# Another order of channels in the gathered copy of a two-layer convolution block

## The chip, the cores and the metric

The kernel runs on eight cores of one Trainium2 chip. Each core computes its own eight images of the batch of 64; the cores exchange nothing. A time is the device time of the slowest core, in microseconds. Differences are told against the kernel before, run on the same chip.

## The reference

The input x is 64 images of 64 channels of 112 x 112 numbers (f32). `_gn` is a group norm over 32 groups of two channels.

```python
def _spiral_offsets(c_in, a_max, t):        # c_in 64, a_max 3, t 8
    for c in range(c_in):
        if 0 <= c < c_in / 2:
            ac = math.floor(2 * a_max / c_in * c)
        else:
            ac = math.floor(2 * a_max - 2 * a_max / c_in * c)
        angle = c * 2 * math.pi / t
        dh, dw = round(ac * math.cos(angle)), round(ac * math.sin(angle))
...
# layer 0: every channel of the normed x is read at its own offset (dh, dw), zero outside; then a 64 x 64 product
x = x + _L0_conv_ref(_gn(x), L0_conv_weight, L0_conv_bias, L0_conv_offsets)
# layer 1: a 64 x 64 product with eight weights a row
x = x + _L1_conv_ref(_gn(x), L1_conv_weights)
```

By this formula `ac` is 0 for channels 0 to 10 and 54 to 63: these are read unmoved. The 43 channels 11 to 53 are moved.

## The kernel before

A core takes its images two at a time. Such a pair fills the 128 rows (partitions) of a tile of `pairs`: rows 0 to 63 (`LOW`) are the channels of one image, rows 64 to 127 (`HIGH`) those of the other. There are four pairs (n = 0 to 3) and three buffers. A pair is loaded in seven chunks of 1792 columns (896 KB), and a chunk is two groups of 896.

Layer 0 needs the moved channels at other places of the plane. For these there is a second copy, `shifted`, in seven tiles, one for each chunk. GpSimd fills a tile with one indirect transfer, called a gather here: each of the 128 rows has an index in `index`, and from there 1792 numbers (7168 bytes) are fetched from x in HBM. The index is the row's channel times the plane, plus its offset, plus the other image's distance (`to_other`: the halves of `shifted` are swapped against those of `pairs`). A channel that is not moved gets an index out of bounds (`SKIPPED`), and nothing is fetched for it. VectorE then overwrites, in `edge`, what lies outside the image with the mean (`row_mask`, `col_mask`), and TensorE adds two products: `w0_plain` with `pairs` (`layer0`, L748 and L749) and `w0_swapped` with `shifted` (`from_shifted`, L703 and L704). VectorE (L617) or ACT (L415) evacuates a group back into `pairs`. Layer 1 (L723, L724) follows a pair later, between the groups of the next pair's layer 0, and SyncE stores its groups.

These waits set the order:
- SyncE's queue loads pair 0 at once, pair 1 when the first gather of pair 0 has landed, pair 2 when its last has landed, and pair 3 chunk by chunk as pair 0's stores free the buffer.
- GpSimd's gathers of pair n wait for one chunk of that pair's own load (`GATHER_AFTER`: chunk 4, 5, 4, 4), then each for the two groups of layer 0 of pair n - 1 that read the same tile of `shifted`.
- VectorE does its work in program order: at the start the index, the matrices and the masks, then the statistics of pair 0 (28 pieces, L515); later the statistics of the next pair between the evacuations.
- ACT issues the transfers of the channels' offsets (L432), evacuates and squares.

```python
for j in range(CHUNKS):
    if n > 0:
        pool.wait_ge(l0_filled, (n - 1) * GROUPS + (j + 1) * CHUNK_GROUPS)
    nc.gpsimd.indirect_dma_start(
        shifted[j][:], None, x_elements,
        bass.IndirectOffsetOnAxis(ap=index[:, n, j:j + 1], axis=0),
        bounds_check=SHARE + 2 * HALO - 1, oob_is_err=False).then_inc(gathered[j], 16)
```

Of the kernel before, what the change touches and what calls it, by code (L numbers as in the profile page):

```python
# [66 lines left out]

IDENTITY, SAME_GROUP, FIRST_TAP = 0, P, 2 * P
# [11 lines left out]
def build(nc, x, offsets, parameters, out):  # L80
# [10 lines left out]
    with ExitStack() as ctx:  # L91
# [11 lines left out]
        group_mean = sb("group_mean", [P, C])  # L103
        group_share = sb("group_share", [P, C])
# [19 lines left out]
        offs = sb("offs", [P, 2], i32)  # L124
        offs_f = sb("offs_f", [P, 2])
        flat_shift = sb("flat_shift", [P, 1])
        unmoved = sb("unmoved", [P, 1])
# [13 lines left out]
        params_loaded, offsets_loaded = sem("params_loaded"), sem("offsets_loaded")  # L141
        matrices_ready, w1_spread, w1_placed = sem("matrices_ready"), sem("w1_spread"), sem("w1_placed")
# [220 lines left out]
        def _(pool):  # L363
            nc.gpsimd.iota(start[:], [[CHUNK, CHUNKS]], base=HALO, channel_multiplier=PLANE).then_inc(starts_ready, 1)
# [22 lines left out]
        def _(act):  # L387
# [43 lines left out]
            for rows in (LOW, HIGH):  # L431
                act.dma_start(offs[rows, :], channel_offsets).then_inc(offsets_loaded, 16)  # L432
# [37 lines left out]
        def _(dve):  # L470
# [10 lines left out]

            V.memset(to_other[LOW, :], float(C * PLANE))
            V.memset(to_other[HIGH, :], -float(C * PLANE))
            V.memset(x1_sums[:, :, 1, SQUARES:], 0.0)
            dve.wait_ge(offsets_loaded, 32)
            then(V.tensor_copy(offs_f[:], offs[:]))
            then(V.scalar_tensor_tensor(flat_shift[:], offs_f[:, 0:1], float(W), offs_f[:, 1:2], ALU.mult, ALU.add))
            then(V.tensor_scalar(unmoved[:], flat_shift[:], 0.0, None, ALU.is_equal))
            then(V.scalar_tensor_tensor(gather_shift[:], unmoved[:], SKIPPED, flat_shift[:], ALU.mult, ALU.add))
            then(V.tensor_tensor(gather_shift[:], gather_shift[:], to_other[:], ALU.add))  # L490
            dve.wait_ge(starts_ready, 1)
# [6 lines left out]
            V.tensor_scalar(group_mean[:], params[:, SAME_GROUP:SAME_GROUP + P:HALVES], 1 / HALVES, None, ALU.mult)  # L498
            V.tensor_scalar(group_share[:], params[:, SAME_GROUP:SAME_GROUP + P:HALVES], 1 / (HALVES * PLANE), None,
                            ALU.mult).then_inc(matrices_ready, 1)  # L500
            for side in range(2):
                for k in range(PAD):


                    past, op = ((0.0, ALU.is_lt), (float(PAD - 1), ALU.is_gt))[side]
                    V.tensor_scalar(row_mask[:, side, k:k + 1], offs_f[:, 0:1], float(k), past, ALU.add, op)
                    V.tensor_scalar(col_mask[:, side, k:k + 1], offs_f[:, 1:2], float(k), past, ALU.add, op)
            w0_rows = params[:, W0_ROW:W0_ROW + C]
            then(V.tensor_scalar(w0_unmoved[:], w0_rows, unmoved[:], None, ALU.mult))
            then(V.tensor_tensor(w0_moved[:], w0_rows, w0_unmoved[:], ALU.subtract))  # L510
# [176 lines left out]
        def _(pe):  # L687
# [86 lines left out]
            def x_group_stats(n):  # L774
                number = x_chain(n)
                pe.wait_ge(moments_ready, number + 1)
                wait_turn(pe, ("stats", number))
                bank = stats_bank("stats", number)
                for rows in (LOW, HIGH):
                    ins = nc.tensor.matmul(bank[rows, PLAIN_STATS:PLAIN_STATS + 3], group_mean[rows, :],  # L780
                                           moments[rows, :], start=True, stop=True)
                ins.then_inc(plain_stats, 1)
                pe.wait_ge(plain_stats, number + 1)
                for rows, others in ((LOW, HIGH), (HIGH, LOW)):
                    ins = nc.tensor.matmul(bank[others, SWAPPED_STATS:SWAPPED_STATS + 3], group_mean[rows, :],
                                           moments[rows, :], start=True, stop=True)
                ins.then_inc(stats_ready, 1)
# [133 lines left out]
```

## Time and profile before

| | us |
|---|---|
| three runs | 248.74, 256.02, 246.91 |
| their median | 248.74 |
| the profiled execution, time | 248.16 |
| its span on the slowest core (core 4) | 246.4 |
| TensorE busy | 163.0 |
| VectorE busy | 159.4 |
| ACT busy | 111.9 |
| GpSimd busy | 41.6 |

The span is the time from the first to the last instruction of the slowest core; the 1.8 us beside it are what lies around the program. All rows below are of that core. Busy time is a share over stages that differ, so a stretch is read by its own rows.

### The profile page before, as it was taken

To read this page: it belongs to the slowest core of one execution; us is meant where nothing else is said; L and a number is where in the kernel's file an instruction comes from. 1 tells how busy PE (TensorE), PEld (TensorE's weight loads), DVE (VectorE), ACT (ScalarE), POOL (GpSimd) and SP (SyncE) were. 2 spreads that over 40 slices of the span, in tenths; PEclk is the share of its full clock that TensorE was granted. 3 is DMA by queue.
4 is the path that set the end of the run, shared out by engine and by line. 5 is a ranking of instruction groups with operands and counts; after the bars stand their busy time and mean duration, and the time that the engine had idled before them with its cause. 6 is when DMAs were issued, how large, how long until landed. Compare 5 with 4: busy or idle time off the path is not lost.

```text
span 246.4 us, 3941 instructions; the slowest of 8 cores (237.8 to 246.4 us)
## 1 busy us (share of the span) xinstructions
PE 163.0 (66%) x1508; PEld 80.9 (33%) x1508; DVE 159.4 (65%) x388; ACT 111.9 (45%) x145; POOL 41.6 (17%) x48
## 2 busy tenths in 40 slices
PE   0030049997105668996999998575999999689200
PEld 0020025542002224341545643142646544236100
DVE  3978752747984269999738779936387787427300
ACT  2020001994700138577757795465144666546300
POOL 8933700000640011121110001611000000000000
PEclk9999999999955999999999999979799999899955
DMA  5999999994999997598999998999997468597996
GB/s 82 286 320 347 305 311 327 336 325 190 308 299 331 317 337 252 208 305 296 266 312 345 303 321 249 318 310 316 304 345 249 165 151 248 202 257 251 308 332 197
DMA packets 13267, 69.15 MB, mean 281 GB/s; under 512 B 3032, under 2 KB 3160, under 8 KB 13248
## 3 DMA queue, kind: packets, MB, share of 16 engines
q1 hardware_dynamic: 9056, 51.63, 66.2%
q0 software_dynamic: 4032, 17.27, 21.6%
q8 instruction: 12, 0.20, 0.3%
q14 instruction: 7, 0.06, 0.1%
q10 hardware_dynamic: 160, 0.00, 0.0%
HBM read 51.63 MB, written 25.69 MB: 314 GB/s over the span
## 4 chain that ended last, share of the span: by engine, by line
DMA 40%; PE 33%; DVE 8%; issue 4%; ACT 3%; SPq 2%; POOL 2%; another core or an unknown queue 1%; POOLq 0%
DMA shifted<-in_x,index 20%; DMA pairs<-in_x 14%; PE slot L748 10%; PE l_slot L723 10%; PE slot L703 9%; DMA out<-pairs 6%; DVE pairs L617 4%; DVE bn L515 2%; POOL shifted L381 2%; ACT pairs L408 2%; PE slot L723 2%; SPq L319 1%; ACT square_out L397 1%; PE l_slot L724 1%
## 5 line engine op out<-in xcount | busy, mean ns | idle before, releaser
L748 PE MATMUL slot<-pairs,w_plain 64*64 64x448 f32 x200 | 89.0, 573 | 8.2 <-DVE pairs L617 6.7
L749 PE MATMUL slot<-pairs,w_plain 64*64 64x448 f32 x200 | 89.1, 574 | 0.0
L703 PE MATMUL slot<-shifted,w_swapped 64*64 64x448 f32 x200 | 86.3, 556 | 3.1 <-remote 3.0
L704 PE MATMUL slot<-shifted,w_swapped 64*64 64x448 f32 x200 | 86.8, 558 | 0.0
L723 PE MATMUL l_slot<-pairs,w_scaled 64*64 64x448 f32 x200 | 79.1, 568 | 0.7 <-ACT pairs L408 0.7
L724 PE MATMUL l_slot<-pairs,w_scaled 64*64 64x448 f32 x200 | 79.0, 568 | 0.0
L515 DVE BATCH_NORM_STATS2 bn<-pairs 128x6 f32<-128x448 f32 x112 | 61.8, 612 | 5.7 <-DMA pairs<-in_x 5.7
L397 ACT ACTIVATE square_out<-pairs,shift_guess 128x1792 bf16<-128x1792 f32 (+1 forms) x32 | 51.2, 1599 | 25.2 <-DVE pairs L617 24.2
L617 DVE TENSOR_SCALAR_CACHE_REDUCE pairs<-slot,bias 128x896 f32<-128x896 f32 x39 | 44.7, 1145 | 26.0 <-PE slot L704 25.8
L381 POOL DMA_INDIRECT shifted<-in_x,index x28 | 28.0, 998 | 128.0 <-PE slot L704 58.2
L408 ACT ACTIVATE pairs<-l_slot,bias 128x896 f32<-128x896 f32 x39 | 37.8, 994 | 13.7 <-PE l_slot L724 13.7
L748 PEld LDWEIGHTS slot<-pairs,w_plain 64*64 64x64 f32 x200 | 24.9, 139 | 38.5 <-DVE pairs L617 20.4
L723 PEld LDWEIGHTS l_slot<-pairs,w_scaled 64*64 64x64 f32 x200 | 25.2, 139 | 17.7 <-issue 9.8
L703 PEld LDWEIGHTS slot<-shifted,w_swapped 64*64 64x64 f32 x200 | 23.6, 135 | 20.9 <-issue 17.0
L749 PEld LDWEIGHTS slot<-pairs,w_plain 64*64 64x64 f32 x200 | 24.9, 139 | 0.0
L724 PEld LDWEIGHTS l_slot<-pairs,w_scaled 64*64 64x64 f32 x200 | 24.8, 139 | 0.0
L415 ACT ACTIVATE pairs<-slot,bias 128x896 f32<-128x896 f32 x11 | 11.1, 1005 | 28.1 <-PE slot L704 23.1
L704 PEld LDWEIGHTS slot<-shifted,w_swapped 64*64 64x64 f32 x200 | 23.7, 135 | 0.0
L780 PE MATMUL l_slot<-moments,group_mean 64*64 64x3 f32 x16 | 1.3, 223 | 26.6 <-issue 14.9
L610 DVE COPY_PREDICATED shifted<-col_mask,x_stats 128x96 f32<-128x96 int32 x28 | 8.3, 297 | 11.8 <-DMA shifted<-in_x,index 11.4
L623 DVE TENSOR_SCALAR pairs<-l_slot,bias 128x896 f32<-128x896 f32 x11 | 12.7, 1150 | 4.4 <-PE l_slot L724 4.4
L425 ACT ACTIVATE x_small<-x_small 128x2 f32<-128x2 f32 x4 | 0.8, 203 | 25.5 <-DVE x_small L541 25.5
(97 smaller groups left out, 163.5 us busy)
## 6 DMA issues: line engine op xcount, KB each, us to landing
pairs<-in_x SPq DMA_DIRECT2D x28, 896.0 KB, 17.0
out<-pairs SPq DMA_DIRECT2D x28, 448.0 KB, 6.6
out<-pairs SPq DMA_DIRECT2D x12, 896.0 KB, 7.4
out<-pairs SPq DMA_DIRECT2D x8, 224.0 KB, 4.8
shifted<-in_x,index POOLq DMA_INDIRECT x28, 24.4
params<-in_parameters SPq DMA_DIRECT2D x2, 119.5 KB, 3.5
offs<-in_offsets ACTq DMA_DIRECT2D x2, 0.5 KB, 2.6
```

Of the source, the lines that this page charges most:

```text
L381: nc.gpsimd.indirect_dma_start(shifted[j][:], None, x_elements, bass.IndirectOffsetOnAxis(ap=index[:, n, j:j + 1], axis=0), bounds_check=S ...
L397: nc.scalar.activation(square_out[:, 0:(end - first) * GROUP], pair(n)[:, first * GROUP:end * GROUP], ACT.Square, bias=shift_guess[:, n % ...
L408: nc.scalar.activation(pieces_of(pair(n), g), l1_slot_of(t), ACT.Identity, bias=bias1[:, n % 2, side:side + 1]).then_inc(l1_evacuated, 1)
L515: return V.bn_stats(bn[:, k, :], pair(n)[:, k * PIECE:(k + 1) * PIECE])
L617: V.tensor_scalar(pieces_of(pair(n), g), slot_of(t), bias0[:, n % 2, :], None, ALU.add, ALU.add, accum_out=x1_sums[:, n % 2, 0, g:g + 1]). ...
L623: V.tensor_scalar(pieces_of(pair(n), g), l1_slot_of(t), bias1[:, n % 2, 1:2], None, ALU.add).then_inc(l1_added, 1)
L703: nc.tensor.matmul(into[HIGH, :], weight[LOW, :], piece[LOW, :], start=False, stop=True)
L704: ins = nc.tensor.matmul(into[LOW, :], weight[HIGH, :], piece[HIGH, :], start=False, stop=True)
L723: nc.tensor.matmul(into[to_low, :], weight[LOW, :], piece[LOW, :], start=True, stop=True)
L724: ins = nc.tensor.matmul(into[to_high, :], weight[HIGH, :], piece[HIGH, :], start=True, stop=True)
L748: nc.tensor.matmul(into[LOW, :], weight[LOW, :], piece[LOW, :], start=True, stop=False)
L749: ins = nc.tensor.matmul(into[HIGH, :], weight[HIGH, :], piece[HIGH, :], start=True, stop=False)
```

## The change

The rows of `shifted` get another order. Within each 32 rows, row r held channel r (of the 32); now it holds channel 8 x (r mod 4) + (r div 4), so that four neighbouring rows hold four channels eight apart, and neighbouring channels lie four rows apart. What is multiplied with `shifted` follows: the offsets are loaded twice (`offs[:, 0]` in the channels' order, `offs[:, 1]` in the new one), the weights of layer 0 a second time (`w0_spread`), and the matrix for the swapped statistics gets its columns in the new order (`spread_mean`). VectorE works out each row's channel from the row's number.

```diff
+QUADRANT, SPREAD = 32, 8
+SPREAD_STEP = QUADRANT // SPREAD
...
-        offs = sb("offs", [P, 2], i32)
...
+        offs = sb("offs", [P, 2, 2], i32)
...
-            nc.gpsimd.iota(start[:], [[CHUNK, CHUNKS]], base=HALO, channel_multiplier=PLANE).then_inc(starts_ready, 1)
+            nc.gpsimd.iota(row[:], [[0, 1]], base=0, channel_multiplier=1).then_inc(starts_ready, 1)
+            nc.gpsimd.iota(start[:], [[CHUNK, CHUNKS]], base=HALO, channel_multiplier=0).then_inc(starts_ready, 1)
...
             for rows in (LOW, HIGH):
-                act.dma_start(offs[rows, :], channel_offsets).then_inc(offsets_loaded, 16)
+                act.dma_start(offs[rows, 0, :], channel_offsets).then_inc(offsets_loaded, 16)
+            for quadrant in range(P // QUADRANT):
+                rows = slice(quadrant * QUADRANT, (quadrant + 1) * QUADRANT)
+                channels = slice(quadrant * QUADRANT % C, quadrant * QUADRANT % C + QUADRANT)
+                act.dma_start(offs[rows, 1, :], channel_offsets[channels, :].rearrange("(b e) d -> e b d", e=SPREAD)) \
+                    .then_inc(offsets_loaded, 16)
+            for quadrant in range(P // QUADRANT):
+                rows = slice(quadrant * QUADRANT, (quadrant + 1) * QUADRANT)
+                channels = slice(quadrant * QUADRANT % C, quadrant * QUADRANT % C + QUADRANT)
+                act.dma_start(w0_spread[rows, :], channel_parameters[channels, W0_ROW:W0_ROW + C]
+                              .rearrange("(b e) d -> e b d", e=SPREAD)).then_inc(w0_spread_loaded, 16)
...
-            dve.wait_ge(offsets_loaded, 32)
+
+            dve.wait_ge(starts_ready, 1)
+            V.tensor_scalar(row_parts[:, 0:1], row[:], SPREAD_STEP - 1, None, ALU.bitwise_and)
+            V.tensor_scalar(row_parts[:, 1:2], row[:], P - QUADRANT, None, ALU.bitwise_and)
+            then(V.tensor_scalar(row_parts[:, 2:3], row[:], QUADRANT - SPREAD_STEP, None, ALU.bitwise_and))
+            then(V.scalar_tensor_tensor(row_channel[:, 0:1], row_parts[:, 0:1], float(SPREAD), row_parts[:, 1:2],
+                                        ALU.mult, ALU.add))
+            then(V.scalar_tensor_tensor(row_channel[:, 1:2], row_parts[:, 2:3], 1 / SPREAD_STEP, row_channel[:, 0:1],
+                                        ALU.mult, ALU.add))
+            then(V.scalar_tensor_tensor(to_other[:], row_channel[:, 1:2], float(PLANE), to_other[:],
+                                        ALU.mult, ALU.add))
+            dve.wait_ge(offsets_loaded, 96)
             then(V.tensor_copy(offs_f[:], offs[:]))
...
+            V.tensor_scalar(spread_mean[:].rearrange("p (q e b) -> p q e b", q=C // QUADRANT, e=SPREAD),
+                            params[:, SAME_GROUP:SAME_GROUP + P:HALVES]
+                            .rearrange("p (q b e) -> p q e b", q=C // QUADRANT, e=SPREAD),
+                            1 / HALVES, None, ALU.mult)
...
-            then(V.tensor_scalar(w0_unmoved[:], w0_rows, unmoved[:], None, ALU.mult))
-            then(V.tensor_tensor(w0_moved[:], w0_rows, w0_unmoved[:], ALU.subtract))
...
+            V.tensor_scalar(w0_unmoved[:], params[:, W0_ROW:W0_ROW + C], unmoved[:, 0:1], None, ALU.mult)
+            dve.wait_ge(w0_spread_loaded, 64)
+            then(V.tensor_scalar(w0_moved[:], w0_spread[:], unmoved[:, 1:2], None, ALU.mult))
+            then(V.tensor_tensor(w0_moved[:], w0_spread[:], w0_moved[:], ALU.subtract))
...
-                    ins = nc.tensor.matmul(bank[others, SWAPPED_STATS:SWAPPED_STATS + 3], group_mean[rows, :],
+                    ins = nc.tensor.matmul(bank[others, SWAPPED_STATS:SWAPPED_STATS + 3], spread_mean[rows, :],
```

At the program's start ACT's row of instructions is this before (`offs` are the offsets, `w_blocks` the weights of layer 1, `w_spread` is `w0_spread`):

```order
L432 DMA offs<-in_offsets 64x2 x2
L434 ACT_TABLE_LOAD
L434 ACTIVATE w_blocks<-slot 128x64 [waits w1_placed]
L425 ACT_TABLE_LOAD
L425 ACTIVATE x_small<-x_small 128x2 [waits variance_ready]
```

and this after:

```order
L445 DMA offs<-in_offsets 64x2 x2
L449 DMA offs<-in_offsets 32x1x2 x4
L454 DMA w_spread<-in_parameters 32x1x64 x4
L457 ACT_TABLE_LOAD
L457 ACTIVATE w_blocks<-slot 128x64 [waits w1_placed]
L438 ACT_TABLE_LOAD
L438 ACTIVATE x_small<-x_small 128x2 [waits variance_ready]
```

Eight transfers stand between the first two and the table load. On VectorE, from the offsets' conversion (CAST) on, this is the row before the index is made:

```order
L484 MEMSET x_sums 128x2x6
L486 CAST offs_f<-offs 128x2 [waits offsets_loaded]
L487 SCALAR_TENSOR_TENSOR flat_shift<-offs_f 128x1 [waits dve_step]
L488 TENSOR_SCALAR unmoved<-flat_shift 128x1 [waits dve_step]
L489 SCALAR_TENSOR_TENSOR gather_shift<-unmoved,flat_shift 128x1 [waits dve_step]
L490 TENSOR_TENSOR gather_shift<-gather_shift,to_other 128x1 [waits dve_step]
```

and after the change:

```order
L508 MEMSET x_sums 128x2x6
L511 TENSOR_SCALAR row_parts<-row 128x1 [waits starts_ready]
L512 TENSOR_SCALAR row_parts<-row 128x1
L513 TENSOR_SCALAR row_parts<-row 128x1
L514 SCALAR_TENSOR_TENSOR row_channel<-row_parts 128x1 [waits dve_step]
L516 SCALAR_TENSOR_TENSOR row_channel<-row_parts,row_channel 128x1 [waits dve_step]
L518 SCALAR_TENSOR_TENSOR to_other<-row_channel,to_other 128x1 [waits dve_step]
L521 CAST offs_f<-offs 128x4 [waits offsets_loaded,dve_step]
L522 SCALAR_TENSOR_TENSOR flat_shift<-offs_f 128x2 [waits dve_step]
```

Six steps on row numbers stand ahead of the wait for the offsets. Later on VectorE, between the masks and the first statistics (BN_STATS), there is now a wait for the second set of weights:

```order
L547 TENSOR_SCALAR col_mask<-offs_f 128x1
L548 TENSOR_SCALAR w_unmoved<-params,unmoved 128x64
L550 TENSOR_SCALAR w_moved<-w_spread,unmoved 128x64 [waits w0_spread_loaded]
L551 TENSOR_TENSOR w_moved<-w_spread,w_moved 128x64 [waits dve_step]
L556 BN_STATS bn<-pairs 128x6 [waits x_loaded0_0,dve_step]
```

Before, the two weight steps read `params` alone and had no such wait. In the loops over pairs the order of all engines is as before.

## Rows read from the trace of the kernel before

**Rows 1.** The page's first line.

```profile
span 246.4 us, 3941 instructions; the slowest of 8 cores (237.8 to 246.4 us)
```

**Rows 2.** The page: chain that ended last, share of the span by line.

```profile
DMA shifted<-in_x,index 20%; DMA pairs<-in_x 14%; PE slot L748 10%; PE l_slot L723 10%; PE slot L703 9%; DMA out<-pairs 6%; DVE pairs L617 4%; DVE bn L515 2%; POOL shifted L381 2%; ACT pairs L408 2%; PE slot L723 2%; SPq L319 1%; ACT square_out L397 1%; PE l_slot L724 1%
```

**Rows 3.** The page: gathers' queue (packets, MB, share); loads (KB, us to landing).

```profile
q0 software_dynamic: 4032, 17.27, 21.6%
...
pairs<-in_x SPq DMA_DIRECT2D x28, 896.0 KB, 17.0
```

**Rows 4.** Stretches: length, busy time per engine (instructions), clock, DMA share, GB/s.

```profile
45.00:52.00 7.00, 7.00 (x80) 3.64 (x78) 4.77 (x10) 6.83 (x11) 0.00 (x0) 1.00 0.99 332
...
55.00:59.00 4.00, 2.59 (x28) 0.89 (x22) 2.58 (x6) 2.23 (x4) 0.00 (x0) 1.00 0.55 214
59.00:63.00 4.00, 3.79 (x27) 1.04 (x20) 3.97 (x9) 1.56 (x5) 0.04 (x1) 1.00 0.66 226
...
92.00:95.00 3.00, 1.99 (x28) 1.21 (x24) 2.73 (x11) 2.24 (x3) 1.29 (x2) 1.00 0.75 261
95.00:99.00 4.00, 3.97 (x43) 1.97 (x36) 3.48 (x8) 2.76 (x4) 0.00 (x0) 1.00 0.67 224
99.00:104.00 5.00, 4.41 (x48) 1.84 (x45) 4.86 (x10) 3.67 (x4) 0.99 (x1) 1.00 0.52 183
...
112.00:120.00 8.00, 5.96 (x68) 2.69 (x60) 6.33 (x18) 5.84 (x9) 0.99 (x1) 1.00 0.86 264
...
150.00:154.00 4.00, 4.00 (x44) 1.58 (x40) 4.00 (x9) 1.14 (x1) 0.99 (x1) 1.00 0.82 213
190.00:200.00 10.00, 10.00 (x104) 5.11 (x102) 8.07 (x14) 5.55 (x6) 0.00 (x0) 1.00 0.56 176
```

The columns of busy time are PE, PEld, DVE, ACT and POOL.

**Rows 5.** DMA queues from 45 to 52 us: packets, MB, share of 16 engines.

```profile
q1 hardware_dynamic: 309, 1.96, 83.7%
q0 software_dynamic: 62, 0.34, 14.4%
```

**Rows 6.** The chain in order of time, two of its steps: start, length, what.

```profile
29.02 24.75 DMA shifted<-in_x,index
...
66.85 25.26 DMA shifted<-in_x,index
```

**Rows 7.** GpSimd in order of time, 55 to 75 us: start, length, what [idle before].

```profile
62.96 0.99 POOL L381 DMA_INDIRECT shifted<-in_x,index  x1 [31.66 <-PE slot L704]
```

**Rows 8.** SyncE in order of time, 55 to 66 us.

```profile
58.64 4.58 SPq L319 DMA_DIRECT2D pairs<-in_x  x7
```

**Rows 9.** VectorE's work on `shifted`: idle before it until (us, times).

```profile
  DMA shifted<-in_x,index: 12.8, 6
```

**Rows 10.** All engines in order of time, the start of the program.

```profile
0.72 1.20 ACTq L432 DMA_DIRECT2D offs<-in_offsets  x2
...
4.48 2.63 DVE L486 CAST offs_f<-offs 128x2 f32<-128x2 int32 x1 [3.41 <-DMA offs<-in_offsets]
...
10.46 0.23 DVE L510 TENSOR_TENSOR w_moved<-params,w_unmoved 128x64 f32<-128x64 f32 x1
10.72 4.31 DVE L515 BATCH_NORM_STATS2 bn<-pairs 128x6 f32<-128x448 f32 x8
...
22.34 1.19 POOL L381 DMA_INDIRECT shifted<-in_x,index  x1 [8.06 <-issue]
...
29.98 0.91 DVE L519 BATCH_NORM_AGGREGATE moments<-bn 128x2 f32<-128x168 f32 x1
30.32 0.99 POOL L381 DMA_INDIRECT shifted<-in_x,index  x1 [0.30 <-issue]
```

**Rows 11.** VectorE's waits from 10 to 30 us: in all, times, longest.

```profile
DVE bn L515 <- DMA pairs<-in_x: 3.9, 5, 1.6
```

**Rows 12.** VectorE's waits for gathers from 40 to 63 us.

```profile
DVE shifted L610 <- DMA shifted<-in_x,index: 3.2, 2, 2.8
...
DVE shifted L606 <- DMA shifted<-in_x,index: 1.4, 1, 1.4
```

More of the change, by code:

```diff
@@ L103, in build @@
         group_mean = sb("group_mean", [P, C])
+        spread_mean = sb("spread_mean", [P, C])
+        w0_spread = sb("w0_spread", [P, C])
         group_share = sb("group_share", [P, C])
@@ L123, in build @@
         x1_small = sb("x1_small", [P, 6])
-        offs = sb("offs", [P, 2], i32)
-        offs_f = sb("offs_f", [P, 2])
-        flat_shift = sb("flat_shift", [P, 1])
-        unmoved = sb("unmoved", [P, 1])
+        offs = sb("offs", [P, 2, 2], i32)
+        offs_f = sb("offs_f", [P, 2, 2])
+        flat_shift = sb("flat_shift", [P, 2])
+        unmoved = sb("unmoved", [P, 2])
+        row = sb("row", [P, 1], i32)
+        row_parts = sb("row_parts", [P, 3], i32)
+        row_channel = sb("row_channel", [P, 2])
         to_other = sb("to_other", [P, 1])
@@ L141, in build @@
         params_loaded, offsets_loaded = sem("params_loaded"), sem("offsets_loaded")
+        w0_spread_loaded = sem("w0_spread_loaded")
         matrices_ready, w1_spread, w1_placed = sem("matrices_ready"), sem("w1_spread"), sem("w1_placed")
@@ L484, in _ @@
             V.memset(x1_sums[:, :, 1, SQUARES:], 0.0)
-            dve.wait_ge(offsets_loaded, 32)
+            dve.wait_ge(starts_ready, 1)
[9 more added lines that the diff above has]
+            dve.wait_ge(offsets_loaded, 96)
             then(V.tensor_copy(offs_f[:], offs[:]))
-            then(V.scalar_tensor_tensor(flat_shift[:], offs_f[:, 0:1], float(W), offs_f[:, 1:2], ALU.mult, ALU.add))
+            then(V.scalar_tensor_tensor(flat_shift[:], offs_f[:, :, 0], float(W), offs_f[:, :, 1], ALU.mult, ALU.add))
             then(V.tensor_scalar(unmoved[:], flat_shift[:], 0.0, None, ALU.is_equal))
-            then(V.scalar_tensor_tensor(gather_shift[:], unmoved[:], SKIPPED, flat_shift[:], ALU.mult, ALU.add))
+            then(V.scalar_tensor_tensor(gather_shift[:], unmoved[:, 1:2], SKIPPED, flat_shift[:, 1:2],
+                                        ALU.mult, ALU.add))
             then(V.tensor_tensor(gather_shift[:], gather_shift[:], to_other[:], ALU.add))
-            dve.wait_ge(starts_ready, 1)
+            dve.wait_ge(starts_ready, 2)
             for n in range(PAIRS):
@@ L505, in _ @@
                     past, op = ((0.0, ALU.is_lt), (float(PAD - 1), ALU.is_gt))[side]
-                    V.tensor_scalar(row_mask[:, side, k:k + 1], offs_f[:, 0:1], float(k), past, ALU.add, op)
-                    V.tensor_scalar(col_mask[:, side, k:k + 1], offs_f[:, 1:2], float(k), past, ALU.add, op)
-            w0_rows = params[:, W0_ROW:W0_ROW + C]
-            then(V.tensor_scalar(w0_unmoved[:], w0_rows, unmoved[:], None, ALU.mult))
-            then(V.tensor_tensor(w0_moved[:], w0_rows, w0_unmoved[:], ALU.subtract))
+                    V.tensor_scalar(row_mask[:, side, k:k + 1], offs_f[:, 1, 0:1], float(k), past, ALU.add, op)
+                    V.tensor_scalar(col_mask[:, side, k:k + 1], offs_f[:, 1, 1:2], float(k), past, ALU.add, op)
+            V.tensor_scalar(w0_unmoved[:], params[:, W0_ROW:W0_ROW + C], unmoved[:, 0:1], None, ALU.mult)
+            dve.wait_ge(w0_spread_loaded, 64)
+            then(V.tensor_scalar(w0_moved[:], w0_spread[:], unmoved[:, 1:2], None, ALU.mult))
+            then(V.tensor_tensor(w0_moved[:], w0_spread[:], w0_moved[:], ALU.subtract))
             def piece_stats(n, k):
```

## The prediction, made before the change was run

> **What bounds the kernel now.** I read the page first for the span [rows 1] and the chain of work that ended last [rows 2]. That chain runs for 20% of the span through gathers into the shifted copy and for 14% through loads, more than through TensorE's layer 0. Then I read the queues [rows 3]: q0, the gathers' queue, has 17.27 MB, which is 28 gathers of 86 rows of 7168 bytes. So 86 of 128 rows are fetched and 42, whose channel is not moved, are skipped. By the reference's formula the moved channels are 11 to 53, 43 in a row, twice.
>
> The table of stretches [rows 4] is the view that matters. With all transfers under way the DMA engines are fully busy and carry 332 GB/s (45 to 52 us). Two stretches fall short though much is still to be moved: 55 to 63 us (DMA share 0.55 and 0.66, 214 and 226 GB/s) and 92 to 104 us (0.75, 0.67, 0.52; 261, 224, 183 GB/s). Each follows a batch of seven gathers, and in each some engines have run out of work while others still have some. How that comes about is in the two queue rows of 45 to 52 us [rows 5]: the last of the first seven gathers was issued at 30.32 us [rows 10], yet here the gathers' queue holds 14.4% of the 16 engines, some 2.3 engines' worth, and the loads 83.7%. Were every engine still dividing its time between the two queues, the shares would be near each other. So a few engines have most of the remaining gather rows, and a gather has landed only when its slowest engine is done.
>
> What waits for that: the chain in order of time has two gather steps of 24.75 and 25.26 us [rows 6]. The second pair's gathers start at 62.96 us [rows 7], after the lagging loads of that pair (GpSimd waits for its chunk 5; the row names TensorE, but that wait asks of it only the first two groups, which ran some 20 us before), and the third pair's loads start at 58.64 us [rows 8], when the first pair's last gather has landed. VectorE, which fixes the edges of a gathered chunk before TensorE may read it, waits 12.8 us in all for gathers [rows 9].
>
> **The change part by part.** *The order of the rows.* Four neighbouring rows of the shifted copy now hold four channels that lie eight apart, not four neighbours. The moved channels are one run, so before the change some groups of four rows have four rows to fetch and some none; afterwards each has two or three. Counted over 32 groups of four rows: 86 rows are 2.7 a group on average, at most 4 before and 3 after. Bytes, number of transfers and skipped rows stay. If an engine's share is made of such neighbouring rows, the engines now finish a gather nearly together. I cost this by stretches: what was moved in a thin stretch would take, at the 332 GB/s of the full one:
> - 55 to 63 us: 4 x 214 + 4 x 226 = 1760 KB, 5.3 us in place of 8: -2.7 us.
> - 92 to 104 us: 3 x 261 + 4 x 224 + 5 x 183 = 2594 KB, 7.8 us in place of 12: -4.2 us.
> - 112 to 120 us (264 GB/s) and 150 to 154 us (213 GB/s): 2112 and 852 KB, 6.4 and 2.6 us: -1.6 and -1.4 us. These lie between transfers that wait for evacuations and stores as well, so I take half: -1.5 us, bounds 0 and -3.0.
> - 190 to 200 us (176 GB/s): TensorE is busy 10.00 of 10.00 us, so DMA is not what is late: 0. The last 16 us are stores: 0.
>
> The bounds of the first two: 0, if VectorE is what is late there (below), and for all of it together the 12.8 us that VectorE waits for gathers [rows 9], plus the 1.4 us of 150 to 154 us: -14.2 us.
>
> The Trainium skill has a rule for which rows an engine gets. Its page "DMA: Bandwidth & Descriptors", section "The descriptor swizzle", gives an engine four neighbouring partitions and the four that lie 32 further on. By that the busiest engines fetch 8 rows of a gather now and 6 afterwards, against a mean of 5.4. The queue rows [rows 5] agree in that a few engines lag, but do not show which. By the rule alone, with 8 rows of a load beside each gather, the two gather steps [rows 6] would shrink by 2/16, 6.3 us, and the time, with the 1.5 us above, would be 240.4 us.
>
> *The matmuls, masks and weights.* TensorE's instructions are the same in number and shape. The swapped weights are loaded in the rows' order, and one matrix more (the group mean with its columns in that order) is made at the start. Nothing in the four loops over pairs changes, so nothing to pay there.
>
> *The start.* ACT issues ten transfers in place of two. Two took 1.20 us [rows 10], so 0.60 each: the offsets are all issued by 0.72 + 6 x 0.60 = 4.3 us, the weight rows by 6.7 us. VectorE waits for six offset transfers in place of two at the conversion (now at 4.48 us), and for four weight transfers ahead of the subtraction (now at 10.46 us). Queued behind both waits are the statistics of the first pair (28 from 10.72 us), behind those the first pair's weights, TensorE's first layer 0 and ACT's first evacuations. The six new small steps on row numbers stand ahead of the offsets' wait, in time that is idle. The nearest row of a small transfer is the present offsets': the second issue ends at 1.92 us and the conversion starts at 4.48 us, 2.6 us; on that the last offsets are there at 6.9 us and the weights at 9.3 us. The conversion, the index and the masks take 6.0 us from 4.48 to 10.46 us, partly under GpSimd's clearing, so the statistics start at about 13 us, 2.4 us late. The cover: they wait 3.9 us for loads up to the last chunk [rows 11], and the indices, ready at about 11 us, are first used at 22.34 us [rows 10]. So 0. Without cover the price is one to one, and the far bound is a landing like that of a large load, 17.0 us [rows 3]; it makes a rival below. Lower bound 0, since nothing at the start is taken away. ACT's first table load moves behind its issues, to about 7 us, far ahead of its use.
>
> **The sum.** The profiled execution has a span of 246.4 us and took 248.16 us; the median of the three runs is 248.74 us, 0.6 us more, so they stand for the same kernel. -2.7 - 4.2 - 1.5 + 0 = -8.4 us; 248.16 - 8.4 = **239.8 us**.
>
> **What is late next.** After 63 us the second pair's statistics on VectorE, after 104 us its evacuations (both busy nearly throughout, rows 4); from 190 us TensorE; at the end the stores. I take these to move forward with the gathers that release them.
>
> **The rivals.**
> - *VectorE takes the place of the gathers.* In the thin stretches it is often full: 3.97 of 4.00 us at 59 to 63, 4.86 of 5.00 at 99 to 104, 4.00 of 4.00 at 150 to 154 [rows 4]. If it is what is late there, only the other parts shorten: 55 to 59 us (856 KB, 2.6 in place of 4, -1.4) and 92 to 99 us (1679 KB, 5.1 in place of 7, -1.9). That gives 248.16 - 3.3 = 244.9 us. Against it: its work there was held up by gathers before, so it is crowded because it started late.
> - *All of the gather waits go*, and 150 to 154 us fills up: 248.16 - 14.2 = 234.0 us. Against it: the bytes are the same, and elsewhere DMA is full already.
> - *The start comes late (slower).* The weight rows, issued until 6.7 us among the first loads, land like these, 17.0 us later [rows 3], at 23.7 us. The statistics, 28 at 0.54 us (4.31 for eight), then end at 39.3 us with 0.5 us for the weights' steps, not at 29.98 [rows 10]: 9.3 us late. The waits for gathers in the first pair's layer 0, 3.2 + 1.4 us [rows 12], swallow 4.6 of it, and if VectorE's crowding then eats the later gains the time is 248.16 + 4.7 = 252.9 us. It decides from a landing after 10.46 + 3.9 = 14.4 us on. Against it: the transfers are small, and the present ones are quick. The Trainium skill has a rule that speaks for it ("DMA: Bandwidth & Descriptors", section "Why a DMA increments its semaphore by 16 and not by 1"): a transfer's engines are limited by its outermost dimension, here 8, so these would go to eight engines only. No row here shows such a transfer.
> - *The change doesn't do what it says:* engines don't get neighbouring rows but, say, every 16th. Then the busiest has 6 rows of a gather now and 8 afterwards (counted over the 128 rows), and the two tails grow; taken as doubled, 248.16 + 6.9 = 255.1 us. Against it: a maximum of 6 where the mean is 5.4 would not leave a tail as long as that of rows 4 and 5.
>
> **How the numbers follow.** The forecast (235 to 243.8 us): 0.62. All waits gone: 0.08. VectorE: 0.20. Late start: 0.05. Another deal of the rows: 0.05. The range of 8 in 10 leaves out the two slower cases and half of the fastest, and takes in VectorE's case with the bound of no gain but for little: 233 to 247.5 us. Two per cent of 248.74 us is 5.0 us, about what a measurement can tell here from no change. Faster by more than that (below 243.8 us): the forecast but for its edge, all of the fastest case and a little of VectorE's, 0.70. Slower by more (above 253.7 us): the other deal and the upper part of the late start, 0.06. Within: 0.24.
>
> **What would show it.** Right: at about 45 to 52 us the gathers' share doesn't trail off at a seventh; the third pair's loads start well ahead of 58.64 us, near 50; the second pair's gathers start some 4 to 5 us ahead of 62.96 us; the stretches that answer to 55 to 63 and 92 to 104 us show DMA above 0.9 or TensorE and VectorE at work earlier; VectorE's wait for gathers falls from 12.8 us to under 6. The start: first statistics at 12 to 14 us, moments still at about 30 us. Wrong: tails of the same length with the new order (another deal of rows), statistics that begin after 14.4 us, or a VectorE that is full from 60 to 110 us while DMA idles.

## The result, and the profile after

| | before | after |
|---|---|---|
| median of four runs, us | 247.82 | 250.28 |
| ratio, 95% interval | | 1.013 [1.008, 1.018] |
| profiled execution, time | 248.16 | 249.17 |
| its span | 246.4 (core 4) | 247.4 (core 1) |

The changed kernel is 1.3% slower, where 3.4% faster was forecast; 250.28 us lies above the upper end of the range, 247.5 us. (Here and below, medians are over all executions, and the ratios leave out those in which one die ran at a lower clock or which took over 1.5% more than the kernel's fastest.)

The order of the rows did what it should, and the start of the program took more than that back. I begin with the start. First the page of after: its first line, the queue that ACT's transfers use, and the chain by line (before: [rows 1, 2]).

```profile
span 247.4 us, 3959 instructions; the slowest of 8 cores (238.2 to 247.4 us)
...
q10 hardware_dynamic: 480, 0.04, 0.2%
...
DVE bn L556 12%; PE slot L744 10%; PE slot L789 10%; PE l_slot L764 9%; DMA shifted<-in_x,index 8%; DMA pairs<-in_x 6%; DMA w_spread<-in_parameters 6%; DMA out<-pairs 5%; DVE pairs L658 5%; PE l_slot L744 3%; ACT pairs L421 2%; PE slot L764 2%; ACTq L449 1%; DVE moments L560 1%; PE l_slot L765 1%
```

Gathers have gone from 20% to 8% of the chain and loads from 14% to 6%. In their place stand the first statistics (12%) and, with 6%, a transfer of 8 KB that is issued once: the weights in the new order. The chain in order of time shows where it lies (start, length, what):

```profile
7.04 0.68 ACTq L454
7.75 14.06 DMA w_spread<-in_parameters
22.38 14.86 DVE bn L556 x28
```

This 8 KB transfer takes 14.06 us. VectorE in order of time shows what that does (start, length, what, in brackets the idle time before it and what ended it); it answers to [rows 10].

```profile
15.19 0.17 DVE L521 CAST offs_f<-offs 128x4 f32<-128x4 int32 x1 [13.35 <-DMA offs<-in_offsets]
...
21.84 0.25 DVE L550 TENSOR_SCALAR w_moved<-w_spread,unmoved 128x64 f32<-128x64 f32 x1 [3.72 <-DMA w_spread<-in_parameters]
...
22.38 14.84 DVE L556 BATCH_NORM_STATS2 bn<-pairs 128x6 f32<-128x448 f32 x28
37.26 0.91 DVE L560 BATCH_NORM_AGGREGATE moments<-bn 128x2 f32<-128x168 f32 x1
```

The conversion starts at 15.19 us in place of 4.48, the statistics at 22.38 in place of 10.72, and the moments at 37.26 in place of 29.98, 7.3 us late. By then the loads have landed: the 28 pieces run back to back, 14.84 us.

Now the gathers. In order of time, SyncE's third pair of loads and GpSimd's first gather of the second pair, which answer to [rows 7, 8]:

```profile
50.97 4.64 SPq L331 DMA_DIRECT2D pairs<-in_x  x7
...
58.93 1.06 POOL L394 DMA_INDIRECT shifted<-in_x,index  x1 [28.39 <-DMA pairs<-in_x]
```

50.97 us stands against 58.64 and 58.93 against 62.96. VectorE's idle time until a gather (us, times) falls from 12.8 us [rows 9] to 4.5:

```profile
  DMA shifted<-in_x,index: 4.5, 2
```

The stretches (columns as in [rows 4]):

```profile
55.00:59.00 4.00, 4.00 (x48) 1.99 (x42) 2.70 (x7) 3.92 (x5) 0.07 (x1) 1.00 0.98 328
59.00:63.00 4.00, 3.66 (x38) 1.54 (x32) 3.96 (x10) 3.35 (x6) 3.19 (x4) 1.00 1.00 332
...
75.00:85.00 10.00, 2.21 (x20) 1.47 (x22) 8.06 (x26) 1.49 (x5) 0.00 (x0) 0.51 1.00 340
85.00:104.00 19.00, 16.99 (x146) 7.97 (x146) 11.64 (x33) 7.84 (x11) 1.98 (x2) 0.90 0.42 138
```

55 to 63 us is full now (DMA 0.98 and 1.00, before 0.55 and 0.66). But from 85 to 104 us DMA is busy for only 0.42 of the time: the transfers are done early and the engines are late. TensorE works 2.21 of 10 us at 75 to 85 us, waiting for the second pair's statistics; their moments stand at 79.00 us. Its granted clock is 0.51 in that stretch, close to the lower of its two levels, but over the span it is 0.935, and 0.926 in before: by these numbers the clock is not what the change lost.

### The profile page after: what moved, and what is told of

Same layout as the page of the kernel before. It is cut to its first block, busy times and chain, and to the rows that moved or that the text cites. A ratio compares the mean times of both kernels' runs of the same rounds, so it can differ in the third digit from the quotient of the medians.

```text
span 247.4 us, 3959 instructions; the slowest of 8 cores (238.2 to 247.4 us)
## 1 busy us (share of the span) xinstructions
PE 163.5 (66%) x1508; PEld 79.9 (32%) x1508; DVE 156.9 (63%) x396; ACT 111.8 (45%) x145; POOL 41.5 (17%) x49
## 4 chain that ended last, share of the span: by engine, by line
PE 39%; DMA 24%; DVE 22%; ACTq 3%; issue 3%; ACT 3%; another core or an unknown queue 1%; POOL 0%; POOLq 0%; DVEq 0%; SPq 0%
DVE bn L556 12%; PE slot L744 10%; PE slot L789 10%; PE l_slot L764 9%; DMA shifted<-in_x,index 8%; DMA pairs<-in_x 6%; DMA w_spread<-in_parameters 6%; DMA out<-pairs 5%; DVE pairs L658 5%; PE l_slot L744 3%; ACT pairs L421 2%; PE slot L764 2%; ACTq L449 1%; DVE moments L560 1%; PE l_slot L765 1%
## 5 line engine op out<-in xcount | busy, mean ns | idle before, releaser
L764 PE MATMUL l_slot<-pairs,w_scaled 64*64 64x448 f32 x200 | 76.9, 555 | 1.3 <-ACT pairs L421 0.8
L765 PE MATMUL l_slot<-pairs,w_scaled 64*64 64x448 f32 x200 | 76.8, 555 | 0.0
L789 PEld LDWEIGHTS slot<-pairs,w_plain 64*64 64x64 f32 x200 | 25.4, 141 | 35.8 <-DVE pairs L658 18.8
L764 PEld LDWEIGHTS l_slot<-pairs,w_scaled 64*64 64x64 f32 x200 | 24.5, 135 | 17.7 <-issue 9.4
L790 PEld LDWEIGHTS slot<-pairs,w_plain 64*64 64x64 f32 x200 | 25.4, 140 | 0.0
L765 PEld LDWEIGHTS l_slot<-pairs,w_scaled 64*64 64x64 f32 x200 | 24.1, 135 | 0.0
L745 PEld LDWEIGHTS slot<-shifted,w_swapped 64*64 64x64 f32 x200 | 23.7, 135 | 0.0
L744 PE MATMUL l_slot<-shifted,w_swapped 64*64 64x448 f32 x24 | 11.2, 616 | 2.4 <-remote 2.4
```

The costliest lines, as they stand in the source:

```text
L744: nc.tensor.matmul(into[HIGH, :], weight[LOW, :], piece[LOW, :], start=False, stop=True)
L745: ins = nc.tensor.matmul(into[LOW, :], weight[HIGH, :], piece[HIGH, :], start=False, stop=True)
L764: nc.tensor.matmul(into[to_low, :], weight[LOW, :], piece[LOW, :], start=True, stop=True)
L765: ins = nc.tensor.matmul(into[to_high, :], weight[HIGH, :], piece[HIGH, :], start=True, stop=True)
L789: nc.tensor.matmul(into[LOW, :], weight[LOW, :], piece[LOW, :], start=True, stop=False)
L790: ins = nc.tensor.matmul(into[HIGH, :], weight[HIGH, :], piece[HIGH, :], start=True, stop=False)
```

## The experiments

The theory: the order of the rows is worth about 7 us, as forecast, and the small transfers that land late at the start cost more than that. The rival: the order is worth 3 us or less (VectorE takes the gathers' place), and the start costs no more than was measured. Ratios are to the kernel before on the same chip; those marked (1), (2), (3) share runs of it, with medians of 245.75, 250.21 and 247.26 us.

**The changed kernel with the waits moved (1).** Only VectorE's order of work changes: the matrices and the first two chunks' statistics stand ahead of the wait for the offsets (the index and the masks behind it), and the new weights are waited for behind all 28 statistics. (The diff shows where they stand now; the same lines go from their old places.)

```diff
+            for k in range(2 * CHUNK_PIECES):
+                piece_stats(0, k)
+            dve.wait_ge(offsets_loaded, 96)
...
+            for k in range(2 * CHUNK_PIECES, PIECES):
...
+            dve.wait_ge(w0_spread_loaded, 64)
+            then(V.tensor_scalar(w0_moved[:], w0_spread[:], unmoved[:, 1:2], None, ALU.mult))
```

> The changed kernel with the same ten small transfers; only VectorE's order at the start is another: the matrices and the first two chunks' statistics come ahead of the wait for the offsets, the weights' wait stands behind the 28 statistics. First theory (the late small transfers hide what the order of rows is worth, about 7 us): moments at 30 to 31 us in place of 37.3 us, second pair's layer 0 some 7 us earlier than in the changed kernel, time 240 to 243.5 us, ratio to before 0.97 to 0.983. Second theory (the order of rows is worth 3 us at most, since evacuations and statistics of the first two pairs are the bound, and the start costs only what was measured): moments at 30 us as well, but 245 to 248 us, ratio 0.99 to 1.0.

Measured: ratio 0.972 [0.967, 0.977]. VectorE in order of time, and then its idle time until a gather:

```profile
15.18 0.17 DVE L646 CAST offs_f<-offs 128x4 f32<-128x4 int32 x1 [0.23 <-DMA offs<-in_offsets]
...
29.44 0.91 DVE L536 BATCH_NORM_AGGREGATE moments<-bn 128x2 f32<-128x168 f32 x1
```

```profile
  DMA shifted<-in_x,index: 1.6, 1
```

The offsets land as late as in after (15.18 us), but nothing is held up: 0.23 us idle in place of 13.35, moments at 29.44. All eight transfers are still there; what cost the time is what was queued behind their waits.

**The start alone (1).** The kernel before, with the eight transfers into tiles that nothing reads, and the two waits. The order of rows is the old one.

```diff
+                act.dma_start(offs_spare[rows, :], channel_offsets[channels, :].rearrange("(b e) d -> e b d", e=8)) \
+                    .then_inc(offsets_loaded, 16)
...
+                act.dma_start(w0_spare[rows, :], channel_parameters[channels, W0_ROW:W0_ROW + C]
+                              .rearrange("(b e) d -> e b d", e=8)).then_inc(w0_spare_loaded, 16)
...
-            dve.wait_ge(offsets_loaded, 32)
+            dve.wait_ge(offsets_loaded, 96)
...
+            dve.wait_ge(w0_spare_loaded, 64)
```

> The kernel before, rows in their old order, with the eight added small transfers (into tiles that nothing reads) and the two longer waits of VectorE. First theory: the start alone costs more than the measured 2.5 us, since the order of rows has given some back: 253 to 258 us, ratio 1.025 to 1.04; statistics begin at 22 us. Second theory: 249 to 252 us, ratio 1.005 to 1.015, for the gathers of the old order hide most of the late start.

Measured: ratio 1.022 [1.016, 1.029], some 5 us, between the two expectations, with the start of after:

```profile
15.17 0.17 DVE L499 CAST offs_f<-offs 128x2 f32<-128x2 int32 x1 [14.11 <-DMA offs_spare<-in_offsets]
...
37.57 0.91 DVE L533 BATCH_NORM_AGGREGATE moments<-bn 128x2 f32<-128x168 f32 x1
```

In this trace VectorE never waits for a gather; with the old order and the old start it waits 12.8 us [rows 9]. So the late start hides the gathers' tails: the moments are 7.6 us late, and 5 us of it show in the time.

**The order alone, made on the chip (1).** No new transfers: two small matmuls a half with a permuted identity put the offsets and the weights into the new order, and VectorE makes its matrices ahead of the index.

```diff
-                act.dma_start(offs[rows, 1, :], channel_offsets[channels, :].rearrange("(b e) d -> e b d", e=SPREAD)) \
...
-                act.dma_start(w0_spread[rows, :], channel_parameters[channels, W0_ROW:W0_ROW + C]
...
+                nc.tensor.matmul(slots[1][rows, 0, 0:C], spread_identity[rows, :], params[rows, W0_ROW:W0_ROW + C],
+                                 start=True, stop=True)
+                ins = nc.tensor.matmul(slots[1][rows, 0, C:C + 2], spread_identity[rows, :], offs_f[rows, 0, :],
+                                       start=True, stop=True)
```

> The new order of rows without the eight small transfers: offsets and weights of layer 0 are put in the new order by two small matmuls with a permuted identity at the start. Statistics begin at 11 to 13 us, moments at 30 us. First theory: 240 to 243.5 us, as late_waits. Second theory: 245 to 248 us.

Measured: ratio 0.970 [0.965, 0.975]; 238.08 us against 245.75. In order of time, its moments, its third pair's loads and the second pair's first gather; then VectorE's idle time until a gather; then the stretches of the forecast:

```profile
28.84 0.91 DVE L556 BATCH_NORM_AGGREGATE moments<-bn 128x2 f32<-128x168 f32 x1
...
50.81 3.93 SPq L331 DMA_DIRECT2D pairs<-in_x  x7
...
57.71 0.99 POOL L394 DMA_INDIRECT shifted<-in_x,index  x1 [26.99 <-DMA pairs<-in_x]
```

```profile
  DMA shifted<-in_x,index: 6.4, 3
```

```profile
55.00:59.00 4.00, 4.00 (x40) 1.90 (x36) 4.00 (x9) 3.92 (x5) 0.99 (x1) 1.00 0.97 324
59.00:63.00 4.00, 0.73 (x4) 0.00 (x0) 4.00 (x9) 3.89 (x7) 3.08 (x4) 1.00 1.01 328
...
92.00:95.00 3.00, 2.72 (x30) 1.16 (x22) 3.00 (x6) 2.29 (x3) 0.98 (x1) 1.00 0.67 228
95.00:99.00 4.00, 3.61 (x38) 1.78 (x42) 3.67 (x9) 3.03 (x5) 0.98 (x1) 1.00 0.96 382
99.00:104.00 5.00, 5.00 (x52) 2.23 (x48) 4.94 (x10) 3.52 (x5) 0.99 (x1) 1.00 0.98 247
```

DMA is full from 55 to 63 us and, but for a remnant of 0.67 at 92 to 95, from 95 to 104 us. VectorE is full from 55 to 63 us too (4.00 of 4.00, twice), and yet the time falls by 7 us: it is crowded earlier, not longer. (The work is some 5 us further on by then, so a window of the same times holds other transfers than in before.)

**The loads held back (1).** After, with SyncE's first load behind all ten small transfers.

```diff
+            sp.wait_ge(offsets_loaded, 96)
+            sp.wait_ge(w0_spread_loaded, 64)
```

> The changed kernel, but SyncE issues the first load of x only when all ten small transfers have landed. If the small transfers are late because their packets take turns with the loads' packets on the same engines, they now land within 3 us of the last issue (8.4 us), at 10 to 11.5 us; the loads start 8 to 9 us later than before, statistics are bound by loads and end at 37 to 39 us, time 249 to 253 us. If they are slow by themselves (short rows, eight engines), they land at about 20 us again and the time is 258 us or more.

Measured: ratio 0.998 [0.993, 1.004], better than I expected: 245.14 us, not 249 to 253, with the moments at 34.78 us, not 37 to 39. ACT's issues, VectorE's conversion, the first load and the moments, in order of time:

```profile
5.46 2.81 ACTq L456 DMA_DIRECT2D w_spread<-in_parameters  x4
...
6.94 0.25 DVE L523 CAST offs_f<-offs 128x4 f32<-128x4 int32 x1 [5.09 <-DMA offs<-in_offsets]
...
9.77 1.30 SPq L331 DMA_DIRECT2D pairs<-in_x  x3
...
34.78 0.91 DVE L562 BATCH_NORM_AGGREGATE moments<-bn 128x2 f32<-128x168 f32 x1
```

With no load beside them the offsets are there at 6.94 us, which is the prediction's 6.9, and the last weights by 9.77, against its 9.3. That the numbers agree is in part luck: the offsets' issue ends at 5.43 us (forecast 4.3), and they land 1.5 us after it (forecast 2.6). In after, among loads, it is 15.19 and 21.84. The loads start 7.8 us later than in after (1.98 us there), and still this kernel is the faster of the two.

**A control for the order (2).** The order on the chip, but with rows 2 and 3 of each four exchanged: the same work at the start, each four holding the channels that it held before.

```diff
-            V.tensor_scalar(row_parts[:, 0:1], row[:], SPREAD_STEP - 1, None, ALU.bitwise_and)
+            V.tensor_scalar(row_parts[:, 0:1], row[:], 1, None, ALU.bitwise_and)
...
-                            .rearrange("p (q b e) -> p q e b", q=C // QUADRANT, e=SPREAD),
+                            .rearrange("p (g l h) -> p g h l", h=2, l=2),
```

> A control for order_on_chip: the same two permuting matmuls and steps, but the second and third row of each four rows of the shifted copy change places and no more, so each four rows fetch as many rows as in the old order. If the gain of order_on_chip (ratio 0.970) comes from spreading the moved channels over the groups of four rows, it is gone here: ratio 0.995 to 1.01, VectorE's wait for gathers back at 11 to 14 us. If it came from the other start or from any change of order, the ratio stays at 0.97 to 0.98.

Measured: ratio 1.002 [0.998, 1.006]. VectorE's wait for gathers is longer than that of before and than expected; the third pair's loads come as late, and the stretch from 55 us is as thin (58.64 us and 0.55 before). Three views:

```profile
  DMA shifted<-in_x,index: 20.6, 9
```

```profile
58.16 3.58 SPq L331 DMA_DIRECT2D pairs<-in_x  x7
```

```profile
55.00:59.00 4.00, 2.50 (x22) 0.79 (x20) 2.19 (x6) 2.55 (x3) 0.00 (x0) 1.00 0.53 213
```

So what counts is which channels stand together in a group of four rows; their order within it does not. That it is the number of moved ones (up to four before, two or three now), and not which planes of x are fetched together, is argued: no run changes the one without the other. By the Trainium skill ("DMA: Bandwidth & Descriptors", section "The descriptor swizzle") four neighbouring rows share an engine; this control and the order made on the chip agree with that.

**Half of the late start (2).** After, with only the wait for the weights, and the two steps that use them, moved behind the statistics.

```diff
             V.tensor_scalar(w0_unmoved[:], params[:, W0_ROW:W0_ROW + C], unmoved[:, 0:1], None, ALU.mult)
-            dve.wait_ge(w0_spread_loaded, 64)
...
             x_moments()
+            dve.wait_ge(w0_spread_loaded, 64)
```

> The changed kernel; only the wait for the second set of weights is moved behind the 28 statistics, the wait for the offsets stays ahead of them. If each us by which the first statistics end late costs the kernel in proportion (29.44 us: ratio 0.972; 37.26 us: 1.013), the statistics begin at 18 us and end at 33 us, ratio 0.987 to 0.995, 242 to 245 us. If only the weights' wait matters (there is cover up to 33 us), the ratio is 0.970 to 0.977.

Measured: ratio 0.979 [0.972, 0.986]. The statistics start at 17.69 us and the moments at 32.57:

```profile
17.69 14.85 DVE L553 BATCH_NORM_STATS2 bn<-pairs 128x6 f32<-128x448 f32 x28
32.57 0.91 DVE L557 BATCH_NORM_AGGREGATE moments<-bn 128x2 f32<-128x168 f32 x1
```

2.6 us late against before, and by the ratio the time still falls by 2%: the wait for the weights is then the greater part of the loss. This is the least sure of the ratios. It rests on four executions of ten, and the median of all ten is 247.95 us against 250.21, a fall of 0.9%.

**Twice the small packets (2, and again in 3).** After, with each weight row fetched as two halves: the same bytes in eight transfers of 128-byte rows, not four of 256.

```diff
+                for side in range(2):
+                    at = side * C // 2
+                    act.dma_start(w0_spread[rows, at:at + C // 2],
...
-            dve.wait_ge(w0_spread_loaded, 64)
+            dve.wait_ge(w0_spread_loaded, 128)
```

> The changed kernel, each of the four weight transfers cut into two of half the row (the same bytes, twice as many packets). If each small packet waits for one large packet of the loads on its engine, sixteen packets and four marks more on each of eight engines take about 20 x 0.36 us longer: the first statistics begin at 28 to 30 us in place of 22.4 us and the time is 256 to 261 us, ratio 1.04 to 1.06. If bytes or the issue set it, they begin at 22 to 24 us, ratio 1.01 to 1.02.

> The weight transfers in halved rows once more, beside the changed kernel. The first statistics start 5 to 6 us after those of the changed kernel. If a late start is paid in proportion, the time is 6 to 7.5 us above the changed kernel's (ratio to before 1.035 to 1.05); if the price levels off, because something that doesn't depend on the first pair sets the time by then, it is 0 to 3 us above (1.01 to 1.025).

Measured: 1.017 [1.010, 1.023] in the first, 1.020 [1.010, 1.030] in the second; after itself, run beside the second:

> The changed kernel once more, beside the next three on the same chip, for their comparison: ratio to before 1.005 to 1.02, statistics from 22.4 us.

1.009 [0.999, 1.020]. From the second run of the halved rows, the queue of ACT's transfers on the page, and VectorE in order of time:

```profile
q10 hardware_dynamic: 640, 0.04, 0.2%
```

```profile
28.72 0.25 DVE L553 TENSOR_SCALAR w_moved<-w_spread,unmoved 128x64 f32<-128x64 f32 x1 [8.87 <-DMA w_spread<-in_parameters]
...
44.15 0.91 DVE L563 BATCH_NORM_AGGREGATE moments<-bn 128x2 f32<-128x168 f32 x1
```

The queue has 160 more packets at the same bytes, and the weights are there 6.3 us later than in the run of after beside it:

```profile
22.39 0.25 DVE L550 TENSOR_SCALAR w_moved<-w_spread,unmoved 128x64 f32<-128x64 f32 x1 [3.84 <-DMA w_spread<-in_parameters]
```

In the first run they are there at 27.24 us. So the landing does not go by bytes. The issue, four transfers longer, ends only 3.4 us later (11.89 us, there 8.52). The edit doubles transfers and packets alike; that it is the packets is read from the queue rows further down. The moments are 6.3 us later too (37.81 there), but by the ratios the times differ by 0.011 only, 2.7 us, with intervals that overlap (by the medians, 251.39 and 249.21, 2.2 us). The first run was expected at 256 to 261 us for its late weights and missed that: the price of a late start levels off. Why, no run settles.

**Gathers sooner (2, and again in 3).** The order on the chip, with gathers that wait for an earlier chunk.

```diff
-GATHER_AFTER = [4, 5, 4, 4]
+GATHER_AFTER = [3, 3, 3, 3]
```

> order_on_chip with the gathers of every pair released by its load's chunk 3 in place of 4, 5, 4, 4. Gathers that land sooner but take turns with the pair's last loads: if layer 0 of a pair is still waited for by its gathers, ratio 0.96 to 0.968; if statistics (loads) are what is late, 0.975 to 0.985.

> order_on_chip with gathers released after chunk 3 once more, beside order_on_chip: 0.96 to 0.968 if gathers still hold layer 0, 0.975 to 0.985 if loads and statistics do, the same within 0.5% if neither.

> order_on_chip once more, on the same chip as the changed kernel: ratio 0.965 to 0.977, so 3.5 to 4.5% under the changed kernel, if the order of rows is worth the 7 us and the start costs the changed kernel the rest.

The first gave no ratio: its five executions lie between 247.41 and 259.57 us, with a median of 253.29. In the second round it measured 1.004 [0.993, 1.014], above all that was expected, and the order on the chip beside it 0.971 [0.959, 0.983]. The whole gain is lost: the second pair's gathers begin at 53.04 us, ahead of its last loads, and its moments stand at 74.96 us in place of 67.21. The two rows are of the sooner gathers and of the order on the chip:

```profile
74.96 0.91 DVE L556 BATCH_NORM_AGGREGATE moments<-bn 128x2 f32<-128x168 f32 x1
```

```profile
67.21 0.91 DVE L556 BATCH_NORM_AGGREGATE moments<-bn 128x2 f32<-128x168 f32 x1
```

**The best version** is the order made on the chip (0.970, 0.971), or the changed kernel with its waits moved (0.972); the intervals do not part them.

## Why the prediction was wrong, point by point

**The order of the rows: right in mechanism, and in size as a total.** It was forecast at -8.4 us, to 239.8 us. Without the late start it measured 238.08, 238.66 and 240.0 us, 0.970 to 0.972 of before, some 7 us less. Its milestones came: loads near 50 us (50.81), gathers 4 to 5 us earlier (57.71, 5.3 earlier). The wait for gathers fell to 6.4 us (forecast: under 6) here and 1.6 us with the waits moved. One sign was badly chosen: the gathers' share at 45 to 52 us was to leave a seventh, and in the order on the chip it is

```profile
q0 software_dynamic: 86, 0.32, 14.0%
```

the same as before [rows 5], because its last gathers now end there. That share showed no few lagging engines. The tail after it does: in before, from 55 to 59 us, the first pair's last gather rows hold about one engine's worth,

```profile
q0 software_dynamic: 19, 0.11, 6.5%
```

and the third pair's loads wait for them until 58.64 us. In the order on the chip no gather packet is left from 52 to 59 us.

The parts of the sum came out less well than the total. In the order on the chip the second pair's moments stand 5.0 us earlier than in before (67.21, 72.19), 1.1 us of which the first pair's have already, and the third pair's 7.6 us earlier (107.85, 115.47). So the first stretch, forecast at -2.7 us, gave more and the second, at -4.2 us, less; after it nothing more was gained, where 1.5 us were forecast. And 92 to 104 us was no tail on a few engines, as the prediction read it: the gathers' queue holds 64.0, 60.9 and 50.5% of the engines in its three parts, and the loads' queue hardly any beside it (11.4, 6.1, 0.4%). By these rows what it gained, it gained by starting earlier. That the sum came so near is in part luck.

**The start: the step that failed, "So 0".** It put the offsets at 6.9 us, the weights at 9.3, the statistics at about 13 and the moments at 29.98. They came at 15.19, 21.84, 22.38 and 37.26. The term put at nothing measured some 10 us (below). The issue was a little undersized: it ends at 8.43 us, forecast 6.7.

```profile
5.56 2.87 ACTq L454 DMA_DIRECT2D w_spread<-in_parameters  x4
```

What failed was the landing: 2.6 us was read from the present offsets, and these are issued from 0.72 to 1.92 us, before the first load. The new ones stand among loads (issued from 1.98 us on). Two queue views of after, 9 to 15 and 15 to 22 us (packets, MB, share of 16 engines), show what that means:

```profile
q1 hardware_dynamic: 299, 1.91, 98.2%
q10 hardware_dynamic: 142, 0.01, 1.5%
```

```profile
q1 hardware_dynamic: 354, 2.25, 96.9%
q10 hardware_dynamic: 134, 0.03, 2.5%
```

480 packets on this queue in all, against 160 before:

```profile
q10 hardware_dynamic: 160, 0.00, 0.0%
```

The 320 new ones are 256 rows and 64 marks, eight small end marks for each of the eight transfers (by the same count the first two have sixteen each: 160 less 128 rows, over two). That fits the rule of the Trainium skill cited in the prediction, which gives such a transfer eight engines. The small packets take hardly any time themselves (1.5%), but on half of the engines they come about one for one with load packets: 142 beside half of 299. A load packet takes 0.315 us there (98.2% of 16 engines for 6 us, over 299). If eight engines share the small ones, an engine passes 18 in 6 us, one in 0.34 us: each waits for about one load packet. By 9 us 204 of the 480 are through; the other 276, 34.5 on each of eight engines, take some 11.7 us at that pace, until 20.7 us, and the weights came at 21.84. The Trainium skill says that an engine takes its queues in turn, a packet at a time ("DMA: Bandwidth & Descriptors", section "Queues, rings and completion order"); these counts, the halved rows and the held loads agree with it. Which engines they are, no row shows; that they are eight is inferred from the marks and the counts.

**The rival of the late start: what happened.** It put the weights at 23.7 us (21.84), the end of the statistics at 39.3 (37.26), and the time at 252.9 us (250.28). Its chance, 0.05, was the error. Its mechanism was near, not the same: it had the weights land like a load, 17.0 us after the issue, and they landed 13.4 us after it, packet by packet among the loads' packets. It also let the later gains come to nothing; in the runs the order still gives a part of them (1.013 against 1.022). "The transfers are small" is no reason against it: a small packet waits its turn behind a large one.

**Its price.** Two parts that each have a run can be set out in a table, as ratios to before:

| | start as before | late start |
|---|---|---|
| old order of rows | 1 | 1.022 |
| new order of rows | 0.970 | 1.013, 1.009 |

The late start alone costs some 5 us, with the new order some 10. The gains and losses do not add: the order shortens waits for gathers, and in the start alone VectorE has none left to shorten. Set beside the first pair's moments, the runs with the new order line up: 28.84 us gives 0.970, 29.44 gives 0.972, 32.57 gives 0.979, 34.78 gives 0.998, 37.26 and 37.81 give 1.013 and 1.009, 44.15 gives 1.020. So a start late by 3 us costs little, the next 5 us cost most, and the last 6 little again; the runs are from different chips, and the one with the loads held back differs in more than the moments. GpSimd shows the other side of it, in after, 64 to 75 us, and then in the order on the chip:

```profile
65.72 0.99 POOL L394 DMA_INDIRECT shifted<-in_x,index  x1 [1.94 <-remote]
70.72 0.99 POOL L394 DMA_INDIRECT shifted<-in_x,index  x1 [4.01 <-PE l_slot L745]
73.73 0.99 POOL L394 DMA_INDIRECT shifted<-in_x,index  x1 [2.02 <-PE slot L745]
```

```profile
64.17 0.99 POOL L394 DMA_INDIRECT shifted<-in_x,index  x1 [0.30 <-issue]
65.47 0.99 POOL L394 DMA_INDIRECT shifted<-in_x,index  x1 [0.30 <-issue]
```

In after, the last gathers of the second pair wait for the first pair's layer 0 on TensorE, which began late; in the other, all seven are issued by 66.5 us.

**VectorE in the gathers' place (0.20): no.** It is full from 55 to 63 us in the order on the chip and the 7 us are gained. **All waits gone: no.** With the waits moved 1.6 us of the waits for gathers are left, and the time is 238.66 us, not 234.0. **Another deal of the rows: no**, by the gain of the order on the chip and by the control. **The cover: right, and too short.** Statistics that start 11.7 us late make moments 7.3 us late; the 4.4 us between are about the 3.9 of load waits [rows 11]. **The matmuls, masks and weights at no cost: right.** TensorE is busy for 163.5 us, before 163.0.

**After the start.** The 7.3 us shrink along the program: moments of the second pair are 6.8 us late (79.00, before 72.19), those of the third 4.3 (119.80, before 115.47). In the second run of after the three are 7.8, 4.0 and 1.8 us late. That they shrink is read from the traces; what absorbs them was not tried.

## What to carry to other kernels

Take the landing time of a small transfer from a row that is issued in the same company: count its packets on one engine and multiply by the time of a large packet there (here 0.315 us), not by its own. Before a wait goes into an engine's program, move behind it only what needs it; here that alone turned 1.013 into 0.972. Where an indirect transfer skips rows, count those that stay in each group of four neighbouring rows, and spread them.

## What the runs showed of the hardware that was not expected

- Small packets beside loads cost by their number: 160 more on ACT's queue took 6.3 us; if eight engines share them, that is 20 on each, 0.32 us apiece, near the 0.34 worked out above.
- Holding all loads back by 7.8 us cost less (0.998 [0.993, 1.004]) than letting eight small transfers run beside them (1.013 [1.008, 1.018], and 1.009 [0.999, 1.020] in a later run, whose interval touches the first).
